# A row of small weights spread over the partitions by a matmul, new orders on every engine, and other duties at the last tile

**Trace summary.** How to read it: one execution, slowest core, us unless ns; L and a number is a source line. 1 busy time by engine, 2 the same in 40 slices (tenths; PEclk the granted TensorE clock), 3 DMA queues, 4 the chain that set the end, 5 groups by cost and what they waited for, 6 DMA issues and landing times.

```text
span 100.2 us, 2046 instructions; the slowest of 8 cores (98.2 to 100.2 us)
## 1 busy us (share of the span) xinstructions
PE 89.8 (90%) x714; PEld 85.7 (85%) x714; DVE 60.1 (60%) x159; ACT 65.6 (65%) x180; POOL 40.2 (40%) x72
## 2 busy tenths in 40 slices
PE   3998993799999999899999999999999999999700
PEld 3997882699989899698899999999999999999600
DVE  0264967899985741379999957822386935620220
ACT  1324443499967999979699919629685516668900
POOL 6832064807672464461279922400259200200300
PEclk9999999999999999999999999999999999999996
DMA  1758998789500000000000000000010000010030
GB/s 50 165 67 256 243 245 324 307 335 404 206 3 3 7 0 0 0 0 3 0 7 0 0 0 0 7 0 0 0 52 0 7 3 0 3 52 7 0 108 3
DMA packets 4172, 7.18 MB, mean 72 GB/s; under 512 B 448, under 2 KB 2624, under 8 KB 3904
## 3 DMA queue, kind: packets, MB, share of 16 engines
q1 hardware_dynamic: 3728, 6.76, 21.2%
q10 hardware_dynamic: 432, 0.27, 1.4%
HBM read 3.88 MB, written 0.52 MB: 44 GB/s over the span
## 4 chain that ended last, share of the span: by engine, by line
PE 71%; DMA 13%; ACT 4%; SPq 3%; DVE 2%; issue 1%; POOLq 1%; POOL 0%
PE ps L991 15%; PE ps L989 15%; DMA f_full<-in_f_t 13%; PE ps L863 13%; PE ps L970 8%; PE ps L1004 4%; PE ps L851 2%; PE ps L923 2%; PE ps L904 2%; PE ps L951 2%; PE ps L950 2%; PE ps L917 2%; PE ps L879 2%; PE ps L940 2%; ACT L506 1%; DVE x L810 1%
## 5 line engine op out<-in xcount | busy, mean ns | idle before, releaser
L644 ACT ACTIVATE h_act<-ps,columns_sb 128x256 f32<-128x256 f32 x32 | 13.7, 480 | 9.6 <-PE ps L991 9.5
L989 PE MATMUL ps<-h_act_hi,h_hi 128*128 128x256 f32 x64 | 16.1, 287 | 0.0
L863 PE MATMUL ps<-ident,prods 128*128 128x128 f32 x128 | 16.0, 274 | 0.0
L991 PE MATMUL ps<-h_act_lo,h_hi 128*128 128x256 f32 x64 | 15.6, 279 | 0.0
L989 PE MATMUL ps<-gate_act_hi,h_hi 128*128 128x256 f32 x64 | 15.5, 281 | 0.0
L991 PE MATMUL ps<-gate_act_lo,h_hi 128*128 128x256 f32 x64 | 15.4, 279 | 0.0
L863 PEld LDWEIGHTS ps<-ident,prods 128*128 128x128 f32 x128 | 14.3, 142 | 1.2 <-DVE prods L313 0.6
L851 PE MATMUL ps<-ident 128*128 128x128 f32 x76 | 12.0, 318 | 1.6 <-POOL ident L407 1.6
L851 PEld LDWEIGHTS ps<-ident 128*128 128x128 f32 x76 | 11.4, 232 | 1.7 <-POOL ident L407 1.6
L991 PEld LDWEIGHTS ps<-h_act_lo,h_hi 128*128 128x128 f32 x64 | 12.1, 189 | 0.0
L991 PEld LDWEIGHTS ps<-gate_act_lo,h_hi 128*128 128x128 f32 x64 | 12.0, 188 | 0.0
(11 more groups left out here) (120 smaller groups left out, 194.6 us busy)
## 6 DMA issues: line engine op xcount, KB each, us to landing
...
w_sb<-in_w SPq DMA_DIRECT2D x1, 320.0 KB, 10.6
...
```

The source lines that it names most:

```text
L644: nc.scalar.activation(act_full[name][:, p % 2, j, :], bank(name, p, j)[:, 0:PTOK], ACT.Gelu, scale=scale[:, j:j + 1]).then_inc(full_ready ...
L863: last = nc.tensor.matmul(to, source[:, b * PT:(b + 1) * PT], ident[:, :], is_transpose=True, start=(b == 0), stop=(b == blocks - 1))
L989: nc.tensor.matmul(to, w_hi[what][:, w_at], act_hi[source][:, p % 2, k, :], start=(k == 0), stop=False)
L991: last = nc.tensor.matmul(to, w_hi[what][:, w_at], act_lo[source][:, p % 2, k, :], start=False, stop=(k == NC - 1))
```

**Old kernel.**

- time, median of 3 runs: 101.94 us (101.31 to 102.69)
- the profiled execution: 101.95 us, span 100.2 us on core 7
- busy, TensorE / VectorE / ScalarE / GpSimd: 89.8 / 60.1 / 65.6 / 40.2 us
- TensorE busy in 12 to 18 us; 18 to 26; 45 to 91: 3.98 of 6.00; 7.80 of 8.00; 45.92 of 46.00
- granted clock, each stretch from 0 to 94.6 us: 1.00
- granted clock, 94.6 to 100.2 us (TensorE idle): 0.84
- `rows_sb` load, 134 KB: issued at 1.70 us, lands 7.1 us later
- `w_sb` (w23) load, 320 KB: issued at 2.64 us, lands 10.6 us later
- DMA in 0 to 6 us; 6 to 12 us; 12 to 18 us: 99; 204; 288 GB/s
- the last matmuls (30, tiles 4 to 7): start at 91.00 us, 3.51 us
- relu(1) and exp(1) on ScalarE: start at 12.57 and 13.20 us

**Task.**

```python
def layernorm(x): return (x - mean(x)) / sqrt(var(x) + 1e-5)

# attention, per token: 16 heads of 8 components, E = 128
xn = rms(x, g1); Q, K, V = xn @ Wq.T, xn @ Wk.T, xn @ Wv.T      # each [H, HD] per token
Q1, Q2 = split(elu(Q)); K1, K2 = split(elu(K))
kv1, kv2 = sum_h(K1 * V) * SCALE, sum_h(K2 * V) * SCALE         # per token, [4, 8]
lmb = exp(l[0]*l[1]) - exp(l[2]*l[3]) + 0.2
attn = 0.8 * rms(Q1 @ kv1 - lmb * (Q2 @ kv2), g2)
attn = rms(attn, g3) + attn
attn = gelu(attn @ W1) @ W2.T + attn

# feed-forward, 128 -> 512 -> 512 -> 512 -> 128, weights in {-1, 0, 1} with a scale per output
h = silu(y @ w1.T * s1) * (y @ w2.T * s2)
h = gelu(h @ h1.T * sh1); h = gelu(h @ h2.T * sh2); ffn = h @ w3.T * s3

x = x + layernorm(attention(layernorm(x)))
x = x + layernorm(ffn(layernorm(x)))
```

**Change tried.**

`rows` is loaded into one partition; a matmul with a row of ones copies it to all 128 in PSUM, and ScalarE copies it to SBUF. Every engine's list is ordered anew, with another assignment of some of the work to VectorE, GpSimd and ScalarE, and other PSUM banks. ScalarE issues the store of tile 7, and TensorE's branch ends with a wait for tile 6's sums, not for its finished output. The lists of the feed-forward part are left out below; they have the same matmuls in another order.

```diff
-    KV_PRODUCTS_ON_POOL = (3, 5, 7)
-    W_PRODUCTS_ON_POOL = (5, 7)
+    KV_PRODUCTS_ON_POOL = (1, 3, 5)
+    W_PRODUCTS_ON_POOL = (3, 5, 7)
...
-        ("x_t", 0): 14, ("qk", 0): 2, ("v", 1): 4, ("kv_t", 0): 3, ("kv", 0): 1, ("token", 3): 10,
-        ("f1", 0, 0): 4,
+        ("rows", 0): 14, ("x_t", 0): 4, ("qk", 0): 2, ("x_t", 2): 3, ("token", 3): 10, ("f1", 0, 0): 4,
...
-        rows_sb = sb("rows_sb", [PT, HD + 2 * E + 4])
+
+        row_length = HD + 2 * E + 4
+        one_row = sb("one_row", [1, row_length])
+        ones_row = sb("ones_row", [1, PT])
+        rows_sb = sb("rows_sb", [PT, row_length])
...
+            elif what == "rows":
+                pe.wait_ge(rows_ready, 1)
...
+        def take_copy_rows(engine, copy):
+            engine.wait_ge(rows_ps, 1)
+            copy(rows_sb[:, :], bank("rows", 0)[:, 0:row_length]).then_inc(rows_ready, 1)
...
-            sp.dma_start(rows_sb[:, :], rows.partition_broadcast(PT)).then_inc(rows_loaded, 16)
+            sp.dma_start(one_row[:, :], rows[None, :]).then_inc(rows_loaded, 16)
...
-            for t in tiles(PAIRS - 1):
-                sp.wait_ge(out_ready, PAIRS + t % PAIR)
-                sp.dma_start(out_v[:, t, :], x1[:, t, :]).then_inc(out_stored, 16)
+            sp.wait_ge(out_ready, PAIRS)
+            sp.dma_start(out_v[:, TILES - 2, :], x1[:, TILES - 2, :]).then_inc(out_stored, 16)
             sp.wait_ge(out_stored, 16 * (PAIRS + 1))
...
+                nc.gpsimd.memset(ones_row[:, :], 1.0).then_inc(small_ready, 1)
...
-            constants(); masks(); scales(); rstd("in", 0); rstd("in", 1); scale_w3(); rstd("in", 2); kv_products(3)
-            rstd("in", 3); centre_w23(); kv_products(5); kv_products(7); w_products(5); w_products(7)
...
+            constants(); masks(); scales(); rstd("in", 0); reorder("v"); rstd("in", 1); rstd("in", 2)
+            rstd("in", 3); kv_products(1); scale_w3(); kv_products(3); centre_w23(); kv_products(5); w_products(3)
+            w_products(5); token_gain(0); w_products(7); rstd("attn", 0); rstd("attn", 1); rstd("mid", 0)
...
-            load_table(EXP_AND_LN); reorder("k"); reorder("v"); copy_x_t(0); relu(0); lambda_exp(); exp(0); copy_x_t(1)
-            v_copy(3); relu(1); exp(1); rests(0); copy_kv_t(0); copy_x_t(2); v_copy(5); relu(2); rests(1); exp(2)
-            copy_x_t(3); rests(2); squares(0); v_copy(7); relu(3); exp(3); head_ln(0); head_exp(0); squares(1)
...
+            load_table(EXP_AND_LN); reorder("q"); reorder("k"); copy_rows(); copy_x_t(0); lambda_exp(); relu(0)
+            v_copy(1); exp(0); copy_x_t(1); rests(0); v_copy(3); relu(1); exp(1); relu(2); rests(1); v_copy(5)
+            exp(2); copy_x_t(3); rests(2); relu(3); exp(3); kv_copy(3); squares(0); head_ln(0); head_exp(0)
...
+            act.wait_ge(out_ready, PAIRS + 1)
+            act.dma_start(out_v[:, TILES - 1, :], x1[:, TILES - 1, :]).then_inc(out_stored, 16)
...
-            stats_in(0); reorder("q"); scale_in(0); stats_in(1); scale_in(1); lambda_products(); gain_columns()
-            lambda_fold(); elu(0); stats_in(2); kv_products(0); kv_products(1); scale_in(2); elu(1); stats_in(3)
-            kv_products(2); w_products(0); w_products(1); scale_in(3); copy_kv_t(1); w23_sums(); elu(2)
...
+            stats_in(0); stats_in(1); scale_in(0); stats_in(2); stats_in(3); lambda_products(); scale_in(1)
+            lambda_fold(); scale_in(2); elu(0); copy_x_t(2); kv_products(0); scale_in(3); elu(1); kv_products(2)
+            copy_kv_t(0); w23_sums(); elu(2); w_products(0); copy_kv_t(1); w_products(1); kv_products(4)
+            w_products(2); elu(3); gain_columns(); kv_products(6); heads(0); kv_products(7); heads(1)
...
+            def spread_rows():
+                to = take_bank("rows", 0)
+                pe.wait_ge(small_ready, 5)
+                pe.wait_ge(rows_loaded, 16)
+                nc.tensor.matmul(to[:, 0:row_length], ones_row[:, :], one_row[:, :], start=True, stop=True
+                                 ).then_inc(rows_ps, 1)
...
-            transpose_x(0); qk(0); v(0); transpose_x(1); v(1); qk(1); kv_transposes(0); kv_transposes(1)
-            transpose_x(2); kv_fold(0); v(2); qk(2); kv_transposes(2); kv_transposes(3); w_transposes(0)
-            transpose_x(3); kv_fold(1); w_transposes(1); v(3); qk(3); w_transposes(2); head_sums(0)
...
+            spread_rows(); transpose_x(0); qk(0); v(0); transpose_x(1); transpose_x(2); v(1); qk(1); qk(2)
+            kv_transposes(0); kv_transposes(1); transpose_x(3); v(2); kv_transposes(2); kv_fold(0)
+            kv_transposes(3); qk(3); v(3); kv_fold(1); w_transposes(0); w_transposes(1); kv_transposes(4)
+            head_sums(0); w_transposes(2); w_transposes(3); kv_transposes(5); head_sums(1); token_sums(0)
...
-                pe.wait_ge(out_ready, PAIRS + 1)
...
+                pe.wait_ge(y_ps, PAIRS)
```

More of the change, by code:

```diff
@@ L39, in layer_program @@
     BANK_USES = [
-        [("x_t", 0), ("kv", 0), ("qk", 3), ("token", 0), ("mlp", 1), ("token", 2), ("mlp", 2), ("f2", 0, 2),
[16 rows of a table removed]
+        [("rows", 0), ("qk", 2), ("kv_t", 2), ("rests", 0), ("attn", 3), ("f2", 0, 2), ("f2", 1, 0), ("f1", 1, 2),
+         ("h1", 1, 1), ("h2", 1, 1), ("f2", 2, 0), ("f1", 2, 3), ("f1", 3, 2), ("h1", 2, 3), ("f2", 3, 1),
+         ("f2", 3, 2), ("h2", 3, 0)],
+        [("x_t", 0), ("kv_t", 0), ("kv", 1), ("token", 0), ("mlp", 0), ("head", 3), ("f1", 0, 2), ("block", 3),
[6 rows of a table added]
+        [("x_t", 1), ("x_t", 3), ("attn", 0), ("token", 1), ("block", 1), ("f2", 0, 0), ("f2", 0, 3),
+         ("h1", 0, 2), ("h1", 1, 2), ("h2", 1, 2), ("f2", 2, 1), ("f1", 3, 0), ("f1", 3, 3), ("h1", 3, 1),
+         ("y", 6)],
+        [("x_t", 2), ("kv_t", 1), ("head", 0), ("kv_t", 3), ("block", 0), ("f1", 0, 1), ("mlp", 3), ("h1", 0, 0),
[5 rows of a table added]
     IDLE_MATMULS = {
-        ("x_t", 0): 14, ("qk", 0): 2, ("v", 1): 4, ("kv_t", 0): 3, ("kv", 0): 1, ("token", 3): 10,
-        ("f1", 0, 0): 4,
+        ("rows", 0): 14, ("x_t", 0): 4, ("qk", 0): 2, ("x_t", 2): 3, ("token", 3): 10, ("f1", 0, 0): 4,
     }
@@ L156, in layer_program @@
         rows_loaded, columns_loaded = sem("rows_loaded"), sem("columns_loaded")
+        rows_ps, rows_ready = sem("rows_ps"), sem("rows_ready")
         w_loaded = {n: sem(n + "_loaded") for n in names}
@@ L457, in scale_w3 @@
                 pool.wait_ge(w23_loaded, 16)
-                pool.wait_ge(rows_loaded, 16)
+                pool.wait_ge(rows_ready, 1)
                 nc.gpsimd.tensor_tensor(w23_sb[:, 1:, :], w23_sb[:, 1:, :],
@@ L490, in low @@
                 take_low(pool, nc.gpsimd, name, p, j)
-            constants(); masks(); scales(); rstd("in", 0); rstd("in", 1); scale_w3(); rstd("in", 2); kv_products(3)
-            rstd("in", 3); centre_w23(); kv_products(5); kv_products(7); w_products(5); w_products(7)
[L494 to L498, removed]
+            constants(); masks(); scales(); rstd("in", 0); reorder("v"); rstd("in", 1); rstd("in", 2)
+            rstd("in", 3); kv_products(1); scale_w3(); kv_products(3); centre_w23(); kv_products(5); w_products(3)
+            w_products(5); token_gain(0); w_products(7); rstd("attn", 0); rstd("attn", 1); rstd("mid", 0)
+            rstd("mid", 1); tokens(2); low("gate", 0, 0); rstd("attn", 2); rstd("attn", 3); low("gate", 0, 3)
+            rstd("mid", 2); rstd("mid", 3); low("h1", 0, 1); rstd("ffn", 0); rstd("ffn", 1); low("h1", 2, 1)
+            low("gate", 3, 2); rstd("ffn", 2)
         @block.scalar
@@ L544, in copy_kv_t, with copy_rows @@
                 take_copy_kv_t(act, copy, p)
+            def copy_rows():
+                take_copy_rows(act, copy)
             def kv_copy(t):
@@ new lines, in _ @@
+            exp(2); copy_x_t(3); rests(2); relu(3); exp(3); kv_copy(3); squares(0); head_ln(0); head_exp(0)
+            squares(1); token_squares(0); copy_kv_t(2); head_ln(1); token_ln(0); head_exp(1); kv_copy(5)
+            token_exp(0); token_squares(1); copy_kv_t(3); token_ln(1); token_exp(1); load_table(GELU_AND_TANH); kv_copy(7)
+            squares(2); mlp_gelu(0); mlp_gelu(1); load_table(EXP_AND_LN); block_squares(0); head_ln(2); head_exp(2)
+            squares(3); token_squares(2); block_squares(1); head_ln(3); mid_squares(0); head_exp(3); token_ln(2)
@@ new lines, in _ @@
+            mid_squares(1); token_exp(2); token_ln(3); token_exp(3); load_table(GELU_AND_TANH); tanh(0, 0); tanh(0, 1)
+            tanh(0, 2); tanh(0, 3); mlp_gelu(2); xn2_high(1); mlp_gelu(3); high("gate", 0, 0); high("gate", 0, 1)
+            high("gate", 0, 2); block_squares(2); block_squares(3); high("gate", 0, 3); tanh(1, 0); tanh(1, 1)
+            mid_squares(2); mid_squares(3); gelu("h1", 0, 0); high("h1", 0, 0); tanh(1, 2); tanh(1, 3)
+            gelu("h1", 0, 1); gelu("h1", 0, 2); high("h1", 0, 1); gelu("h1", 0, 3); high("h1", 0, 2)
@@ new lines, in _ @@
+            high("gate", 1, 2); high("gate", 1, 3); high("h1", 0, 3); gelu("h1", 1, 0); gelu("h1", 1, 1)
```

(153 more changed lines are left out.)

17 lines of the change are left out of this document (removed), and 25 rows, old and new, of the table BANK_USES.

**Forecast.** The prediction took TensorE, which hardly stops from 18 us to 91 us, to bound the kernel, leaving only front and tail to change: 101.94 + 0.3 (front) - 0.9 (tail) gives 101.3 us, range 99.8 to 103.0 us.

**Outcome.** New time over old: 0.9749, so faster.

The changed kernel takes 99.0 us (median of 10 runs, 98.86 to 99.07) beside 101.76 us before (101.0 to 102.82), a ratio of 0.9749 with a 95% interval of 0.9725 to 0.9773. The profiled execution took 99.19 us with a span of 97.5 us on core 3.

What follows compares the result with a forecast made beforehand.

Steps and rivals of the forecast that it cites:

- The tail: End of the kernel, last stores and TensorE's leaving of its branch: 0.7 to 1.0 us gained.
- the earlier leaving of the branch: At the end, TensorE leaves its branch 1.5 us sooner, so part of SyncE's 0.7 us wait for its queue goes.
- The store by ScalarE: At the end, ScalarE issues the last store, which then starts about 0.3 us earlier.
- The front: Before about 20 us, where TensorE idles: weight about 1 us earlier, but read ahead of relu(1) and exp(1); 0.1 to 0.5 us lost.
- The rival, a cold clock after idling in the front: TensorE idles 4 to 5 us before 20 us, resumes at cold pace: 2 to 3 us lost, about 103.5 us; slower by over 2%: 0.19.

**Why the prediction was wrong.**

The forecast was 101.3 us, within 2%, in a range of 99.8 to 103.0 us; the kernel took 99.0 us, 2.7 us or 2.5% less than before, and the range missed it. The main cause of the gain is one line: TensorE jumps out of its branch before the last outputs are made and not after the last of them, so that a jump of 3.3 to 5.0 us and the instruction packet that it fetches no longer stand at the end of the program. With that wait alone put back into the changed kernel it took 101.71 us, as much as before; with the tail's two edits alone in the kernel before it took 99.35 us.

- **The tail, predicted at 0.7 to 1.0 us, brought about 2.4 us (101.75 to 99.35 us, alone).** This is the step that failed. The prediction made the earlier leaving of the branch worth a part of a 0.7 us wait of SyncE for TensorE's queue, and took the 3.1 us wait for the stores as fixed. That 0.7 us wait is the one at the program's start, from 0.0 to 0.7 us, and is 0.7 us in every run. What stood at the end was a term that the sum didn't have: the jump out of the branch, 4.0 us of TensorE's time from the end of the last output at 95.9 us to its arrival at 100.0. And the wait for the stores, held up by the jump's instruction packet, fell from 3.1 to 1.7 us. TensorE leaves its branch 2.3 us sooner, counted from the start of the last 30 matmuls, where 1.5 us was predicted.
- **What leaving the branch costs.** Ahead of the stores the jump takes 3.3 to 3.7 us on the eight cores of the changed kernel. Among them it takes 3.8 to 4.6 us in the kernel before and 3.7 to 5.0 us with the wait put back. In it lies one instruction packet of 16 KB: in the kernel before, the packet starts 0.9 us after the jump does and takes 1.6 us, and the jump ends 1.5 us after it. The Trainium skill, Runtime: NRT & Kernel Launch, section Instruction fetch mechanics, says that a taken branch to a target outside the fetched window forces a DMA fetch before execution goes on, and that blocks are 16 KiB. The trace agrees in that the packet of 16 KB lies inside the jump; it doesn't show what had been fetched before. That the jump is the cause and not the late wait was shown by the kernel before without the branch (it leaves out the exact path, which isn't taken here): with the same late wait and the same stores it took 99.75 us beside 102.08 us, and TensorE was at the end 0.3 us after the last output.
- **What the packet does to the stores.** In both kernels with the late jump, on all sixteen cores, exactly 18 store packets are left when the instruction packet ends, and the first of them starts 0.01 to 0.02 us before its recorded end. They hold 8 KB, a sixteenth of the last two stores' 128 KB, and on core 7 of the kernel before 2 of the stores' 48 landings come 1.7 to 1.9 us after the other 46. That these bytes queue on the same one of the 16 DMA engines as the instruction packet is inferred from this, as no record names the engine. TensorE's late arrival and the late bytes came within 0.1 us of each other, and no run here parts them. An estimate does: with the 3.3 us that the jump takes ahead of the stores, TensorE would have arrived at about 99.3 instead of 100.0 us. By that, of the 1.9 us by which the slowest core's tail became shorter, 0.7 us at most is the crowding of packet and stores, and the rest is the jump's own length, which now runs beside the last outputs.
- **The store by ScalarE, predicted to start 0.3 us earlier, does so in the trace.** Tile 7's store is issued 0.03 us after its output and not 0.32. With it put back alone the kernel took 99.18 us, 0.2 us more by the medians, which is within the interval.
- **The front, predicted at 0.1 to 0.5 us lost, was even or a little better.** The first feed-forward weight was said to land near 15.5 us; ScalarE read it at 11.80 to 13.27 us on the eight cores, 3.4 us earlier than before on the slowest. TensorE, said to go on near 20.0 us, went on at 19.09 us, and its first fold matmul came at 19.99 us. That these lie so near to the forecast is partly luck: the weight came over 2 us earlier, and the sum left out the 1.92 us in which VectorE normalises another pair (from 15.18 us) ahead of the elu that it counted. The last 30 matmuls start at the same 89.43 us on the middle core and 0.9 us earlier on the slowest. With rows and tail but the old orders the kernel took 99.22 us, with the tail alone 99.35 us, with the whole change 99.0 us. So by the medians the rows and the orders together bring 0.35 us, which the intervals don't tell from nothing.
- **The rival, a cold clock after idling in the front, did not come.** From 12 to 20 us TensorE was busy for 7.01 of 8.00 us on core 3 (5.78 before), with 0.8 us as its longest stop, and the granted clock stayed at 1.00 in every stretch up to 94.6 us. relu(1) came late, at 15.05 us, but TensorE had other work until 18.3 us.
